# Router transposes of ten token pairs: from TensorE matmuls to a store, a permuted read-back and a VectorE transpose

## The chip, the cores and the metric

One core of a Trainium2 chip. The metric is the device time of one execution in microseconds (us), median over runs of the slowest (here the only) core.

## What is computed

A graph convolution followed by a mixture of experts, both with residuals, over 3327 tokens of 512 features:

```python
A = adj + eye
A_hat = A * rsqrt(A.sum(1))[:, None] * rsqrt(A.sum(1))[None, :]
x = x + elu((A_hat @ layernorm(x)) @ w)
n = layernorm(x)
g = softmax(relu(n @ gw1 + gb1) @ gw2 + gb2)
top_w, top_idx = top_k(g, 2); top_w = softmax(top_w)
for e in range(8):
    out += combine[:, e:e+1] * (gelu(n @ we1[e] + be1[e]) @ we2[e] + be2[e])
x = x + out
```

`gw1` is 512x256, `we1[e]` 512x1024, `we2[e]` 1024x512.

## The kernel before

Tokens are padded to 26 tiles of 128 rows. Every large matrix product is made of three matmuls (high x high, high x low, low x high), because each operand is split into a rounded fp32r part, made by ScalarE (ACT), and the rest, made by VectorE (DVE).

**First phase.** The first 26 units prepare the tiles: the projected rows `zs` stay in SBUF. The work is a list of 182 units (j, c): chunk c has four output tiles (the last, chunk 6, has two), j runs over the 26 source tiles. A unit loads a 128x512 block of the transposed adjacency (`load_unit`, SyncE, called SP), ACT splits it (`a_split`, L944), DVE makes the rest (`a_rest`, L1105), and TensorE (PE) does 4 x 3 matmuls of 512 columns (`unit`, L1520 to L1522), 2 x 3 in chunk 6. `a_raw`, `a_hi`, `a_lo` are rings of four (`RING`), so ACT and DVE run up to four units ahead of PE, and SP issues the load of unit u once `a_rest` of u-4 is done.

When a chunk closes, its four tiles are handled as two pairs (13 pairs, numbered p; 0 and 1 in chunk 0, and so on). A pair's work is spread over stages, each a unit after the last, that every engine runs in program order between the units: `neg`, `elu0`, `elu1`, `norm0`, `norm1`, `xt0`, `xt1`, `gate`, `logit`, `rank` (`STAGE`, `stage_at`, `events`). PE runs stage s after unit B+s, where B is the last unit of the chunk for its first pair and 12 units later for its second. ACT, DVE and POOL run it at their unit B+s+4 (`REACT`), that is about when PE has finished unit B+s-1. Chunk 5 has its stages 1.5 times and its pairs 6 units apart.

The stages that matter here, for tile q of pair p:

- `elu`, `norm` (DVE): residual, statistics, and the normalised row `x_n[:, q]` (L1139). `norm` waits for POOL's `norm2` (L681, L682), which also stores the row to `out`.
- `store_rows` (POOL, L688): stores `x_n` to the DRAM array `xln`, from which the experts gather later.
- `transpose_x` (PE, L1545 to L1558): four 128x128 fp32 transposes of `x_n` into PSUM bank 6 (`BG`), stages 4 and 5.
- `evac_xt` (ACT, L885) and `xt_rest` (DVE, L1144): bank 6 to `xt_hi`, `xt_lo`.
- `gate` (PE): 24 matmuls of 256 columns with the split `gw1`; `relu_gate` (ACT, L893); `logits` (PE, L1578); `experts` (DVE, L1154 to L1177, with two exponentials on ACT); `ranks` (PE); `slots` (DVE, L1184 to L1195); `scatter_lists` (POOL, L696): four indirect DMAs that put the tokens in the experts' lists.

`choose_early` (DVE) picks experts for the first steps after pairs 9 and 11 are counted (`KNOWN` = (10, 12)); `early_list` and `early_rows` (POOL) load them. SP loads the first expert's `we1` in four parts, one every three units from unit `w1_from`; the first part waits for PE to finish unit 159, because the buffer lies over a tile of `zs`.

**Second phase.** 33 steps of up to 256 rows: gathered rows are turned (the first five by PE, L1641, from columns `d:D:DC`; later ones by DVE's 32x32 block transpose, `turn_rows`, L1290, after gathers that put each quarter row on the partitions it needs), split, multiplied by `we1`, passed through gelu, multiplied by `we2`, and added to `out`. Between the first steps the last pair's router work is fitted in, and DVE computes the schedule of the remaining steps (`schedule_counts`, `schedule_large`, `schedule_small`), a chain of small dependent instructions between the `h_rest` (L1314) of step two.

Two queues matter for the order: every engine executes in program order, and an engine that waits in one stage holds everything behind it.

Of the kernel before, what the change touches and what calls it, by code (L numbers as in the profile page):

```python
# [22 lines left out]
F32 = mybir.dt.float32  # L23
# [8 lines left out]
P = 128  # L32
# [3 lines left out]
D = 512  # L36
# [75 lines left out]
def build(nc, x, adj, adj_t, w, gw1, gb1, gw2, gb2, we1, be1, we2, be2, out):  # L112
    ctx = ExitStack()
    with ctx:
# [160 lines left out]
        x_g = at("x_g", [P, 2, SJ, D], F32)  # L275
        assert arena[0] <= w_at
# [63 lines left out]
        xln_st = [sem(f"xln_st{i}") for i in range(2)]  # L340
        xt_ready = sem("xt_ready")
# [54 lines left out]
        KNOWN = (N_PAIR - 3, LAST)  # L396
        assert all(TOP_K * n * 2 * P - i * PICK * S_ROWS >= E * PICK * S_ROWS for i, n in enumerate(KNOWN))

# [31 lines left out]
        for p in range(N_PAIR):  # L430
# [6 lines left out]
                 "gate": 7, "logit": 9, "rank": 11}  # L437

        def stage_at(p, name):
            return pair_at[p] + int(STAGE[name] * spread[p])  # L440
# [5 lines left out]
        def events(stages, shift, pairs=LAST):  # L446

            found = {}
            for p in range(pairs):
                for name, fn in stages:  # L450
                    found.setdefault(stage_at(p, name) + shift, []).append((fn, p))
            return found
# [57 lines left out]
        def _(sp):  # L510
# [47 lines left out]
            sp.dma_start(gw1_raw[:, :, :], gw1.rearrange("(c p) n -> p c n", p=P)).then_inc(gw1_ld, 16)  # L558
            post = events([("elu0", load_pair_x)], RING, N_PAIR)
            w1_from = last_unit(NCH - 2) + 1 + w1_tile + RING  # L560
# [81 lines left out]
        def _(pool):  # L642
# [97 lines left out]
            def early_rows(p):  # L740

                pool.wait_ge(zero_st, 48)
                for q in range(2):
                    pool.wait_ge(xln_st[q], 16 * LAST)
                for s in range(PICK):
                    gather(step_of(s))
# [44 lines left out]
            for p in range(LAST):  # L791
                work.append((stage_at(p, "norm0") + REACT, 2, norm2, (p, 0)))
                work.append((stage_at(p, "norm1") + REACT, 2, norm2, (p, 1)))
                work.append((stage_at(p, "xt0") + REACT - 1, 3, store_rows, (p, 0)))
                work.append((stage_at(p, "xt1") + REACT - 1, 3, store_rows, (p, 1)))
                work.append((stage_at(p, "rank") + REACT, 4, scatter_lists, (p,)))
                if p == KNOWN[0] - 1:
                    work.append((stage_at(p, "rank") + REACT + 5, 5, early_list, (0,)))
                if p == LAST - 1:
                    work.append((stage_at(p, "xt1") + REACT - 1, 4, early_rows, (p,)))  # L800
# [26 lines left out]
            for q in range(2):  # L827
                pool.wait_ge(xln_st[q], 16 * N_PAIR)
# [34 lines left out]
        def _(act):  # L863
# [18 lines left out]

            def evac_xt(p, q):
                act.wait_ge(xt_ready, 2 * p + q + 1)
                act.activation(xt_hi[:, :, q * P:(q + 1) * P],  # L885
                               bank[router_bank(p)][:, :].rearrange("p (c n) -> p c n", c=DC),
                               ACT.Copy).then_inc(xt_hi_done, 1)
# [14 lines left out]
            def split_gw1(_):  # L902
# [3 lines left out]
            post = events([("elu0", lambda p: exp_neg(p, 0)), ("elu1", lambda p: exp_neg(p, 1)),  # L906
                           ("xt0", lambda p: evac_xt(p, 0)), ("xt1", lambda p: evac_xt(p, 1)),
# [160 lines left out]
        def _(dve):  # L1068
# [64 lines left out]
            def norm(p, q):  # L1133
                t = 2 * p + q
                dve.wait_ge(rstd2_done, t + 1)
                dve.wait_ge(mv2_done, t + 1)
                if p > 0:
                    dve.wait_ge(xln_st[q], 16 * p)
                dve.tensor_scalar(x_n[:, q, :], x_in[:, q, :], mv2[:, q, 0:1], rstd2[:, q, :],  # L1139
                                  ALU.subtract, ALU.mult).then_inc(xl_done, 1)  # L1140

# [62 lines left out]
            def choose_early(i):  # L1204
# [10 lines left out]
                for v in range(i):  # L1215
# [8 lines left out]
                           ("xt0", lambda p: xt_rest(p, 0)), ("xt1", lambda p: xt_rest(p, 1)),  # L1224
# [204 lines left out]
            def schedule_small():  # L1429
# [13 lines left out]
                link(dve.tensor_scalar(is_odd[:, :], odd_e[:, :], float(E - 1), None, ALU.is_le))  # L1443
                link(dve.tensor_tensor(odd_r[:, :], odd_r[:, :], s_b[:, N_LEFT:N_LOOK, 0], ALU.subtract))
# [43 lines left out]
            for m in range(4):  # L1488
                h_rest(one, m)
                w1_rest(two, m)  # L1490
                if m == 1:
                    slots(LAST)
            xe_rest(two)
# [8 lines left out]
            h_rest(two, 2)  # L1502
            schedule_small()
            h_rest(two, 3)
# [12 lines left out]
        def _(pe):  # L1517
# [27 lines left out]
            def transpose_x(p, q):  # L1545
                t = 2 * p + q
                pe.wait_ge(xl_done, t + 1)
                if t == 0:
                    pe.wait_ge(nt_lo_done, NT)
                elif t == 2 * LAST:  # L1550
                    pe.wait_ge(bank_read, NT)
                else:
                    pe.wait_ge(xt_lo_done, t)
                if p > 0:
                    pe.wait_ge(g_done, GC * p)
                for d in range(DC):
                    last = pe.transpose(bank[router_bank(p)][:, d * P:(d + 1) * P], x_n[:, q, d * P:(d + 1) * P],  # L1557
                                        ident[:, :])  # L1558
# [230 lines left out]
```

## Time and profile before

| | |
|---|---|
| median of 3 runs | 1308.14 us (1305.1 to 1309.99) |
| profiled execution, its own time | 1303.33 us |
| its span, first to last instruction | 1301.7 us |
| TensorE clock granted, mean | 0.999 of 2.4 GHz |
| busy: PE, DVE, ACT, POOL | 98%, 68%, 56%, 44% of the span |

The profile is of one execution. A line such as L1557 is a line of the kernel. PEld is the load of the stationary operand, which overlaps PE. Matmuls are pipelined: a row's duration is longer than the distance to the next start, and the distance is what a matmul costs.

### The profile page before, as it was taken

How to read it: one execution, taken by the hardware profiler on the slowest of the kernel's cores; microseconds unless marked ns; L12 is line 12 of the kernel's file. 1: busy time of each engine (PE TensorE's matmuls, PEld its weight loads, DVE VectorE, ACT ScalarE, POOL GpSimd, SP SyncE). 2: the span in 40 equal slices, each digit the busy share in tenths (PEclk: the TensorE clock that was granted, in tenths of full speed). 3: DMA queues.
4: the chain of work that ended last, by engine and by line, in shares of the span. 5: the costliest groups of instructions: out<-in, count | busy, mean ns of one | idle time of the engine just before them, and what ended most of it. 6: DMA issues, size and time to landing. Idle time of an engine off the chain costs nothing.

```text
span 1301.7 us, 22530 instructions
## 1 busy us (share of the span) xinstructions
PE 1275.9 (98%) x7435; PEld 1109.5 (85%) x7435; DVE 890.7 (68%) x1622; ACT 731.9 (56%) x1180; POOL 569.2 (44%) x641
## 2 busy tenths in 40 slices
PE   6999999999999999999999999999999999999997
PEld 5888888888888888878888898998899998888996
DVE  6555455554455544566776877988879789797985
ACT  6888742322323323233653776767667766776863
POOL 3334232211222112223433564766657665675751
PEclk9999999999999999999999999999999999999999
DMA  9999955444554444547734867566672786862331
GB/s 353 404 384 394 322 194 144 106 120 119 134 140 116 109 130 125 137 114 226 228 51 117 271 178 213 157 175 201 189 191 61 197 256 171 272 187 56 65 63 27
DMA packets 146517, 231.01 MB, mean 177 GB/s; under 512 B 39520, under 2 KB 78176, under 8 KB 146448
## 3 DMA queue, kind: packets, MB, share of 16 engines
q1 hardware_dynamic: 122016, 175.54, 43.7%
q0 software_dynamic: 24432, 54.59, 17.1%
q8 instruction: 38, 0.62, 0.2%
q14 instruction: 31, 0.25, 0.1%
HBM read 257.83 MB, written 30.96 MB: 222 GB/s over the span
## 4 chain that ended last, share of the span: by engine, by line
PE 89%; DVE 4%; issue 2%; DMA 2%; POOL 1%; ACT 1%; SPq 0%; POOLq 0%; DVEq 0%; ACTq 0%
PE bank L1520 29%; PE bank L1522 28%; PE bank L1521 28%; POOL x_g L726 1%; PE bank L1557 1%; PE bank L1578 1%; PE bank L1529 1%; DMA row_in<-adj_in 1%; DMA w_raw<-we_in 1%; DMA x_g<-xln,row_x 0%; DVE w_lo L1269 0%; PE bank L1671 0%; DVE h_lo L1314 0%; POOL out_rows L813 0%; ACT w_hi L969 0%
## 5 line engine op out<-in xcount | busy, mean ns | idle before, releaser
L1520 PE MATMUL bank<-zs,a_hi 128*128 128x512 f32 x676 | 268.2, 397 | 0.7 <-DVE a_lo L1105 0.7
L1522 PE MATMUL bank<-zs,a_lo 128*128 128x512 f32 x676 | 264.1, 391 | 0.0
L1521 PE MATMUL bank<-zs,a_hi 128*128 128x512 f32 x676 | 263.2, 389 | 0.0
L726 POOL DMA_INDIRECT x_g<-xln,row_x x196 | 226.9, 1158 | 75.1 <-issue 49.3
L1520 PE MATMUL bank<-xe_hi,w_hi 128*128 128x256 f32 x832 | 232.4, 279 | 1.0 <-DVE xe_lo L1282 0.6
L1522 PE MATMUL bank<-xe_hi,w_lo 128*128 128x256 f32 x832 | 229.9, 276 | 0.0
L1521 PE MATMUL bank<-xe_lo,w_hi 128*128 128x256 f32 x832 | 229.9, 276 | 0.0
L1105 DVE TENSOR_TENSOR a_lo<-a_raw,a_hi 128x512 fp32r<-128x512 f32 (+1 forms) x182 | 116.9, 648 | 123.0 <-ACT a_hi L944 122.1
L944 ACT ACTIVATE a_hi<-a_raw 128x512 fp32r<-128x512 f32 (+1 forms) x182 | 108.6, 597 | 154.7 <-PE bank L1522 137.6
L1520 PE MATMUL bank<-w_hi,h_hi 128*128 128x512 f32 x472 | 185.9, 394 | 2.8 <-DVE h_lo L1314 2.8
L979 ACT ACTIVATE w_hi<-w_raw 128x1024 fp32r<-128x1024 f32 x124 | 129.6, 1059 | 99.8 <-PE bank L1522 93.3
L1522 PE MATMUL bank<-w_hi,h_lo 128*128 128x512 f32 x472 | 184.0, 390 | 0.0
L1521 PE MATMUL bank<-w_lo,h_hi 128*128 128x512 f32 x472 | 183.9, 390 | 0.0
L696 POOL DMA_INDIRECT lists<-pay,slot x52 | 57.2, 1100 | 289.0 <-DVE base L1195 276.8
L1275 DVE TENSOR_TENSOR w_lo<-w_raw,w_hi 128x1024 fp32r<-128x1024 f32 x124 | 149.7, 1222 | 39.5 <-ACT w_hi L979 39.0
L1269 DVE TENSOR_TENSOR w_lo<-w_raw,w_hi 128x1024 fp32r<-128x1024 f32 x124 | 149.8, 1216 | 22.7 <-ACT w_hi L969 22.7
L813 POOL DMA_INDIRECT out_rows<-y_sb,list_r x51 | 97.1, 1905 | 141.2 <-DVE y_sb L1310 133.3
L1520 PEld LDWEIGHTS bank<-xe_hi,w_hi 128*128 128x128 f32 x832 | 156.2, 188 | 1.8 <-DVE xe_lo L1282 1.1
L1521 PEld LDWEIGHTS bank<-xe_lo,w_hi 128*128 128x128 f32 x832 | 156.3, 188 | 0.0
L1522 PEld LDWEIGHTS bank<-xe_hi,w_lo 128*128 128x128 f32 x832 | 156.3, 188 | 0.0
L1522 PEld LDWEIGHTS bank<-zs,a_lo 128*128 128x128 f32 x676 | 126.8, 188 | 27.6
L1520 PEld LDWEIGHTS bank<-zs,a_hi 128*128 128x128 f32 x676 | 127.0, 188 | 25.6 <-DVE a_lo L1105 0.7
(224 smaller groups left out, 2291.6 us busy)
## 6 DMA issues: line engine op xcount, KB each, us to landing
w_raw<-we_in SPq DMA_DIRECT2D x248, 512.0 KB
row_in<-adj_in SPq DMA_DIRECT2D x52, 832.0 KB, 6.9
a_raw<-adj_t_in SPq DMA_DIRECT2D x156, 256.0 KB, 3.1
x_in<-x_in SPq DMA_DIRECT2D x52, 256.0 KB, 4.8
be_sb<-be_in POOLq DMA_DIRECT2D x31, 256.0 KB, 6.1
out_rows<-x_in POOLq DMA_DIRECT2D x26, 256.0 KB, 4.0
xln<-x_n POOLq DMA_DIRECT2D x26, 256.0 KB, 4.7
a_raw<-adj_t_in SPq DMA_DIRECT2D x26, 128.0 KB, 3.8
```

The source lines that it names most:

```text
L696: pool.indirect_dma_start(out=lists[:, :], out_offset=bass.IndirectOffsetOnAxis(ap=slot[:, p % 2, q, k:k + 1].bitcast(U32), axis=0), in_=p ...
L726: pool.indirect_dma_start(out=x_g[:, b, jj, g * PW:(g + 1) * PW], out_offset=None, in_=xln_part[:, :], in_offset=bass.IndirectOffsetOnAxis ...
L813: pool.indirect_dma_start(out=out[:, :], out_offset=bass.IndirectOffsetOnAxis(ap=tokens[:, jj, 0:1].bitcast(U32), axis=0), in_=y_sb[:, st. ...
L944: act.activation(a_hi[:, u % RING, 0:n], a_raw[:, u % RING, 0:n], ACT.Copy).then_inc(a_hi_done, 1)
L979: act.activation(w2_hi[:, 2 * m:2 * m + 2, :], w2_raw[:, 2 * m:2 * m + 2, :], ACT.Copy).then_inc(w2_hi_done, 1)
L1105: dve.tensor_tensor(a_lo[:, u % RING, 0:n], a_raw[:, u % RING, 0:n], a_hi[:, u % RING, 0:n].bitcast(F32), ALU.subtract).then_inc(a_lo_done, 1)
L1269: dve.tensor_tensor(w1_lo[:, :, m * 256:(m + 1) * 256], w1_raw[:, :, m * 256:(m + 1) * 256], w1_hi[:, :, m * 256:(m + 1) * 256].bitcast(F3 ...
L1275: dve.tensor_tensor(w2_lo[:, 2 * m:2 * m + 2, :], w2_raw[:, 2 * m:2 * m + 2, :], w2_hi[:, 2 * m:2 * m + 2, :].bitcast(F32), ALU.subtract). ...
L1520: pe.matmul(dst, a_h, b_h, start=start, stop=False)
L1521: pe.matmul(dst, a_h, b_l, start=False, stop=False)
L1522: return pe.matmul(dst, a_l, b_h, start=False, stop=stop)
L1529: last = pe.transpose(bank[BN + j % 2][:, d * P:(d + 1) * P], x_n[:, j % 2, d * P:(d + 1) * P], ident[:, :])
```

## The change

For pairs 0 to 9 (`TURNED` = 10) the PE transposes of the router are gone. ACT stores each normalised tile to `xln` on its own DMA queue (in place of POOL's store), waits for it, and loads it back with four DMAs into `x_p`, so that quarter b of the row lies on partitions 32b to 32b+31. DVE turns it by 32x32 blocks into bank 6. These pairs get a stage table of their own: `store` 3 and 4, `back` 5 and 6, `turn0` 6, `xt0` and `turn1` 7, `xt1` 8, and gate, logit, rank at 9, 11, 13 instead of 7, 9, 11. The feature order of the turned rows is (p c), so `gw1` is loaded in that order, and the PE transposes that remain (pairs 10 to 12) read `x_n[:, q, d:D:DC]`.

Beside it: `w1_from` moves by four units (RING); `slots` of the last pair moves ahead of `w1_rest(two, 1)`; the schedule's first nine instructions of `schedule_small` become `schedule_odd`, and `h_rest(two, 3)` stands between the two.

```diff
+        x_p = over("x_p", [P, 2, D], F32, nt_at)
+        xt_st = [sem(f"xt_st{i}") for i in range(2)]
+        xp_ld = [sem(f"xp_ld{i}") for i in range(2)]
+        TURNED = KNOWN[0]
+        STAGE_TURNED = {**STAGE, "store0": 3, "store1": 4, "back0": 5, "back1": 6, "turn0": 6, "xt0": 7, "turn1": 7, "xt1": 8, "gate": 9, "logit": 11, "rank": 13}
-            return pair_at[p] + int(STAGE[name] * spread[p])
+            return pair_at[p] + int((STAGE_TURNED if p < TURNED else STAGE)[name] * spread[p])
+                    if name not in STAGE and p >= TURNED:
+                        continue
-            sp.dma_start(gw1_raw[:, :, :], gw1.rearrange("(c p) n -> p c n", p=P)).then_inc(gw1_ld, 16)
+            sp.dma_start(gw1_raw[:, :, :], gw1.rearrange("(p c) n -> p c n", p=P)).then_inc(gw1_ld, 16)
-            w1_from = last_unit(NCH - 2) + 1 + w1_tile + RING
+            w1_from = last_unit(NCH - 2) + 1 + w1_tile + 2 * RING
...
+                pool.wait_ge(xt_ready, 2 * TURNED)
                 for q in range(2):
-                    pool.wait_ge(xln_st[q], 16 * LAST)
+                    pool.wait_ge(xt_st[q], 16 * TURNED)
+                    pool.wait_ge(xln_st[q], 16 * (LAST - TURNED))
...
-                work.append((stage_at(p, "xt0") + REACT - 1, 3, store_rows, (p, 0)))
-                work.append((stage_at(p, "xt1") + REACT - 1, 3, store_rows, (p, 1)))
+                if p >= TURNED:
+                    work.append((stage_at(p, "xt0") + REACT - 1, 3, store_rows, (p, 0)))
+                    work.append((stage_at(p, "xt1") + REACT - 1, 3, store_rows, (p, 1)))
...
+            def store_turned(p, q):
+                t = 2 * p + q
+                act.wait_ge(xl_done, t + 1)
+                act.dma_start(xln[t * P:(t + 1) * P, :], x_n[:, q, :]).then_inc(xt_st[q], 16)
+
+            def load_turned(p, q):
+
+                t = 2 * p + q
+                act.wait_ge(xt_st[q], 16 * (p + 1))
+                if p > 0:
+                    act.wait_ge(xt_ready, t - 1)
+                for b in range(PLANES):
+                    act.dma_start(x_p[b * PP:(b + 1) * PP, q, :].rearrange("y (g w) -> y g w", g=PLANES),
+                                  xln[t * P:(t + 1) * P, b * PW:(b + 1) * PW]
+                                  .rearrange("(g y) w -> y g w", y=PP)).then_inc(xp_ld[q], 16)
...
+                           ("store0", lambda p: store_turned(p, 0)), ("store1", lambda p: store_turned(p, 1)),
+                           ("back0", lambda p: load_turned(p, 0)), ("back1", lambda p: load_turned(p, 1)),
...
+            def turn_x(p, q):
+
+                t = 2 * p + q
+                dve.wait_ge(xp_ld[q], 16 * PLANES * (p + 1))
+                if t == 0:
+                    dve.wait_ge(nt_lo_done, NT)
+                else:
+                    dve.wait_ge(xt_lo_done, t)
+                if p > 0:
+                    dve.wait_ge(g_done, GC * p)
+                dve.transpose(bank[BG][:, :].rearrange("p (c g y) -> p g c y", c=DC, g=PLANES),
+                              x_p[:, q, :].rearrange("p (g x c) -> p g c x", g=PLANES, c=DC)).then_inc(xt_ready, 1)
...
-                           ("xt0", lambda p: xt_rest(p, 0)), ("xt1", lambda p: xt_rest(p, 1)),
+                           ("turn0", lambda p: turn_x(p, 0)), ("xt0", lambda p: xt_rest(p, 0)),
+                           ("turn1", lambda p: turn_x(p, 1)), ("xt1", lambda p: xt_rest(p, 1)),
...
-            def schedule_small():
+            def schedule_odd():
...
+            def schedule_small():
+
...
                 h_rest(one, m)
-                w1_rest(two, m)
                 if m == 1:
                     slots(LAST)
+                w1_rest(two, m)
...
             h_rest(two, 2)
+            schedule_odd()
+            h_rest(two, 3)
             schedule_small()
-            h_rest(two, 3)
...
+                if p < TURNED:
+                    return
-                    last = pe.transpose(bank[router_bank(p)][:, d * P:(d + 1) * P], x_n[:, q, d * P:(d + 1) * P],
-                                        ident[:, :])
+                    last = pe.transpose(bank[router_bank(p)][:, d * P:(d + 1) * P], x_n[:, q, d:D:DC], ident[:, :])
```

## Rows read from the trace of the kernel before

**Rows 1.** The page, part 1: busy us, share of the span, instructions

```profile
PE 1275.9 (98%) x7435; PEld 1109.5 (85%) x7435; DVE 890.7 (68%) x1622; ACT 731.9 (56%) x1180; POOL 569.2 (44%) x641
```

**Rows 2.** By stretch: length, busy PE, PEld, DVE, ACT, POOL, clock, DMA share, GB/s

```profile
160.00:560.00 400.00, 399.96 (x1990) 335.38 (x1989) 208.14 (x555) 128.69 (x233) 94.09 (x123) 1.00 0.49 130
```

**Rows 3.** Timeline of PE, pair 0: start us, us, line, operation, tiles, shape, count

```profile
177.52 0.39 PE L1520 MATMUL bank<-zs,a_hi 128*128 128x512 f32 x1
...
180.24 0.60 PE L1557 MATMUL bank<-ident,x_n 128*128 128x128 f32 x4
...
180.91 0.39 PE L1521 MATMUL bank<-zs,a_hi 128*128 128x512 f32 x1
...
197.71 0.95 PE L1578 MATMUL bank<-gw_sb,g_t 128*128 128x8 f32 x8
```

**Rows 4.** The instructions of L1290: ns min/median/max, first and last start

```profile
L1290 DVE STREAM_TRANSPOSE bank<-x_g x49: 1048/1100/1121, 733.7 to 1269.7; 128x512 f32<-128x512 f32 x49
```

**Rows 5.** The chain that ended last, about 1139 us: start us, us, what

```profile
1138.65 0.38 SPq L612
1139.12 0.38 SPq L612
```

**Rows 6.** DMA issues, 160 to 560 us: count, KB each, median us to landing

```profile
a_raw<-adj_t_in SPq DMA_DIRECT2D x126, 256.0 KB, 2.8
x_in<-x_in SPq DMA_DIRECT2D x20, 256.0 KB, 3.8
```

**Rows 7.** The tile xln, 160 to 560 us: its DMAs (POOL's stores) to landing

```profile
DMA to landing us min/median/max: 3.0/4.5/6.0
```

**Rows 8.** Timeline of DVE, end of pair 0 and start of pair 1

```profile
198.70 0.18 DVE L1154 TENSOR_TENSOR lg<-bank,gb_sb 128x16 f32<-128x16 f32 x1 [2.10 <-PE bank L1578]
...
204.39 0.17 DVE L1184 TENSOR_TENSOR rb<-bank,base 128x16 f32<-128x16 f32 x1
...
205.84 0.69 DVE L1105 TENSOR_TENSOR a_lo<-a_raw,a_hi 128x512 fp32r<-128x512 f32 x1
206.45 0.75 DVE L1112 TENSOR_SCALAR e_neg<-y_raw 128x512 f32<-128x512 f32 x2
...
208.54 0.69 DVE L1126 SCALAR_TENSOR_TENSOR y_raw<-e_neg,y_raw 128x512 f32<-128x512 f32 x1
...
213.71 0.55 DVE L1139 TENSOR_SCALAR x_n<-x_in,mv,rstd 128x512 f32<-128x512 f32 x1
```

**Rows 9.** Timeline of POOL after pair 0's slots

```profile
206.10 1.35 POOL L696 DMA_INDIRECT lists<-pay,slot  x1 [25.82 <-DVE base L1195]
...
211.35 0.20 POOL L681 TENSOR_TENSOR pk<-mv,ln_add 128x1 f32<-128x1 f32 x1
...
212.51 0.63 POOL L683 DMA_DIRECT2D out_rows<-x_in  x1
```

**Rows 10.** Waits of PE, 560 to 720 us: total us, times, longest

```profile
PE bank L1557 <- issue: 1.8, 1, 1.8
PE bank L1520 <- DVE h_lo L1314: 1.6, 1, 1.6
PE bank L1641 <- DVE base L1195: 0.9, 1, 0.9
```

**Rows 11.** Waits of SP's queue: total us, times, longest

```profile
SPq L569 <- PE bank L1522: 3.2, 2, 2.8
```

**Rows 12.** Timeline of DVE: the last pair's slots, and the schedule in step two

```profile
661.98 1.22 DVE L1269 TENSOR_TENSOR w_lo<-w_raw,w_hi 128x1024 fp32r<-128x1024 f32 x1 [0.26 <-ACT w_hi L969]
...
695.03 0.17 DVE L1444 TENSOR_TENSOR odd_r<-odd_r,s_b 128x7 f32<-128x7 f32 x1
...
697.71 0.68 DVE L1314 TENSOR_TENSOR h_lo<-bank,h_hi 128x512 fp32r<-128x512 f32 x1
```

**Rows 13.** PE weight loads by tile, x_n and x_g: ns min/median/max, first and last start

```profile
L1557 PEld LDWEIGHTS bank<-ident,x_n x80: 138/139/140, 180.0 to 544.2; 128*128 128x128 f32 x80
L1641 PEld LDWEIGHTS bank<-ident,x_g x40: 195/209/219, 620.3 to 713.1; 128*128 128x128 f32 x40
```

More of the change, by code:

```diff
@@ L827, in _ @@
             for q in range(2):
-                pool.wait_ge(xln_st[q], 16 * N_PAIR)
+                pool.wait_ge(xln_st[q], 16 * (N_PAIR - TURNED))
             for s in range(PICK, EARLY):
@@ L1136, in norm @@
                 dve.wait_ge(mv2_done, t + 1)
-                if p > 0:
-                    dve.wait_ge(xln_st[q], 16 * p)
+                if p > TURNED:
+                    dve.wait_ge(xln_st[q], 16 * (p - TURNED))
+                elif p > 0:
+                    dve.wait_ge(xt_st[q], 16 * p)
                 dve.tensor_scalar(x_n[:, q, :], x_in[:, q, :], mv2[:, q, 0:1], rstd2[:, q, :],
                                   ALU.subtract, ALU.mult).then_inc(xl_done, 1)
+            def turn_x(p, q):
[9 more added lines that the diff above has]
+                              x_p[:, q, :].rearrange("p (g x c) -> p g c x", g=PLANES, c=DC)).then_inc(xt_ready, 1)
             def xt_rest(p, q):
@@ L1546, in transpose_x @@
                 t = 2 * p + q
+                if p < TURNED:
+                    return
                 pe.wait_ge(xl_done, t + 1)
-                if t == 0:
-                    pe.wait_ge(nt_lo_done, NT)
-                elif t == 2 * LAST:
+                if t == 2 * LAST:
                     pe.wait_ge(bank_read, NT)
@@ L1553, in transpose_x @@
                     pe.wait_ge(xt_lo_done, t)
-                if p > 0:
-                    pe.wait_ge(g_done, GC * p)
+                pe.wait_ge(g_done, GC * p)
                 for d in range(DC):
-                    last = pe.transpose(bank[router_bank(p)][:, d * P:(d + 1) * P], x_n[:, q, d * P:(d + 1) * P],
-                                        ident[:, :])
+                    last = pe.transpose(bank[router_bank(p)][:, d * P:(d + 1) * P], x_n[:, q, d:D:DC], ident[:, :])
                 last.then_inc(xt_ready, 1)
```

## The prediction

> **What bounds it now.** I read the page's busy times first: PE is busy 1275.9 of the 1301.7 us of the span [rows 1]. A share that high can hide stages with another limit, so next the busy times by stretch. From 160 to 560 us, where the ten pairs run, PE is busy 399.96 of 400 us at the full 2.4 GHz (clock 1.00), DVE 208 and ACT 129 [rows 2]: no wait ends last there, PE's own work does. What leaves PE's queue there shortens the run by its whole distance on PE, as long as the engines behind it still deliver in time. Third, PE's list of waits just after that stretch, for the edits at the end (below).
>
> The sum is made against the profiled execution (1303.33 us, span 1301.7); the median of the runs is 1308.14, 4.8 higher, and the gain is taken off that. A measurement of this kernel can tell about 0.5%, 6.5 us, from no change.
>
> **What is removed: 8.9 us.** Twelve unit matmuls lie between the starts at 177.52 and 180.24, so one costs 2.72 / 12 = 0.227 us and a unit 2.72. The four transposes and the matmul behind them take from 180.24 to 180.91, so a tile's transposes cost 0.67 - 0.227 = 0.44 us [rows 3]. Ten pairs are 20 tiles: 20 x 0.443 = 8.9 us. All of it is on the path.
>
> **What is added, off PE.** Per tile DVE does one block transpose, 1.10 us by the same operation in the second phase [rows 4]; 22 us in all, in DVE's 192 idle us. ACT issues five DMAs; SP's issues of 128 pieces start 0.47 us apart [rows 5], so 2.4 us per tile, 47 in all, against 271 idle us. POOL loses 20 stores, which nobody waited for. The cover for all this is the ring: ACT and DVE run up to four units, 10.9 us, ahead of PE. If it is used up, PE waits; the first place is the gate, whose xt_lo now hangs on two DMA trips in a row.
>
> **Does xt_lo come before the gate?** Call S the time from a store's issue to its landing, L that of the last of the four loads. Neither is in the trace. Nearest for S are POOL's stores of the same 256 KB, 3.0 / 4.5 / 6.0 us [rows 7]; nearest for L are SP's loads of 256 KB, 2.8 us one at a time, 3.8 two at a time [rows 6]. I take L = 2.8 (pieces 0.47 us apart, the last only 64 KB) and S = 3.5, between POOL's minimum and median, since the adjacency loads on a hardware queue land sooner than POOL's stores. Both ends stay for the range.
>
> Time zero is when PE has finished unit B; the gate falls due at unit B+9, 9 x 2.72 = 24.5.
>
> *First pair of a chunk*: nothing new stands ahead of its norm, so I take when it is done from pair 1 before the change. PE starts the logits at 197.71 after unit B-3; they hold it some 0.8 of their 0.95, three units follow, so zero is at 206.7 [rows 3]; norm0 ends at 213.71 + 0.55 [rows 8], 7.5 after zero. ACT reaches stage 5 only at 11.5 (four units and a split of 0.6), and finds the store landed for S up to 3.9. It issues four, splits when unit B+5 is done (13.6), and starts its last issue for q = 1 at 15.6; that lands L later, turn 1.1, ACT's copy and DVE's rest 1.3 (two of the 0.69 of a_lo, the same shape): ready at 18.1 + L = 20.9. No stall up to L = 6.4.
>
> *Second pair* (five of the ten): the new rank stage, 13, of the first pair falls into this pair's elu0, so slots and POOL's scatter run ahead of it. The logits now follow unit B-1, so from there to zero PE needs 0.8 + 2.72; experts start 1.0 after the logits do (198.70 to 197.71), at -2.6. Experts and two a_rest take 204.39 - 198.70 = 5.7, of which one a_rest (0.6) is not yet due; neg 0.75, two a_rest 1.2: slots start near 3.8 and last 1.45 (204.39 to 205.84): 5.25. DVE's two elu and the a_rest between take 5.2 (208.54 to 213.71): free at 10.4. But POOL starts its four scatters 0.26 after slots and is busy with them 5.25 us (206.10 to 211.35), then needs 1.16 for the rstd that norm0 waits for [rows 9]: 5.25 + 0.26 + 5.25 + 1.16 = 11.9, norm0 done at 12.5. ACT waits in store0 until then, with its splits behind it; the a_lo that this delays are due 2 us later or more. Then: store lands 12.5 + S, fourth issue starts 1.4 later, lands L later, turn 1.1, a_rest 0.6, xt_rest of q = 0 0.6, turn of q = 1 1.1, ACT's copy and DVE's rest 1.3, and some 0.2 of semaphores: ready at 18.8 + S + L. So PE waits max(0, S + L - 5.7) at each of five gates; with 3.5 + 2.8 that is 0.6, **3.0 us** in all. Behind such a wait stand only units whose a_lo are ready.
>
> The Trainium skill ("DMA: Bandwidth & Descriptors", section on the anatomy of one DMA) puts a DMA at about 2.0 us fixed, mostly the receipt of the write, plus its bytes at 436 GB/s: an estimate from it is S = 2.6 and L = 2.2, no wait at any gate, and a sum of 1296.4. The trace has longer times for the same sizes.
>
> **Edits at the end.** (a) w1_from: SP waited 2.8 us for unit 159 with adjacency loads behind it [rows 11]; the late block held ACT's copy of xt_hi of pair 10, xt_lo came late and PE waited 1.8 us before pair 10's second transposes [rows 10]. That wait goes, but slots of pair 9 and choose_early now come two units later, right ahead of pair 10, and DVE is some 1.2 us behind; late next is the same xt_lo, by about 0.7. Between 0 and 1.8 I take 1.1. The four loads go out four half-size units, 5.4 us, later, which their use leaves room for. (b) slots of the last pair before w1_rest: route_done comes one w_lo (1.2 us, [rows 12]) earlier, PE's 0.9 us wait for base goes. (c) schedule_odd: h_rest(two, 3) runs at 695.03, where the first instruction after the nine starts, instead of 697.71 [rows 12]; PE's wait of 1.6 us goes, less 0.1 because xe_lo of step three is ready only then: 1.5. The schedule is 0.6 us later; step four's rows and weights have several us. (d) 24 remaining transposes read strided columns: weight loads of 209 ns for 139 [rows 13], between 0 (overlapped) and 24 x 0.07 = 1.7; I take -0.7. gw1's order changes only its load, long before its use: nothing; were it late, it would cost only pair 0's gate.
>
> **Sum**: 8.9 - 3.0 + 1.1 + 0.9 + 1.5 - 0.7 = 8.7 us. 1303.3 becomes 1294.6; on the median 1308.1 becomes **1299.4**.
>
> **Rivals.**
> 1. *The gates of the second pairs come late and eat the gain.* Place and price as above: 5 us for each us of S + L over 5.7. Without stalls the gain is 11.7, so the sign turns at S + L = 8.0. With 4.5 + 3.8, both medians of the trace, the wait is 2.6 per gate, 13 in all: 1309.4, no change. Slower by over 0.5% needs S + L above 9.4; POOL's longest store 6.0 with 3.8 gives 9.8, 20.5 us lost: 1316.9. For: two trips in series, ACT in order, the scatter ahead of norm2. Against: a hardware queue, small loads. Chance 0.26.
> 2. *DVE becomes the bound*: the turns and the waits for x_p delay a_lo beyond the ring. Were each 1.10 us turn on the path, 22 us come in for 11.7 that go: 1318.4. Against: DVE idles half the stretch. Chance 0.03. The Trainium skill ("VectorE: DVE Perf Modes", "Rules for kernel authors") says to transpose 128x128 on TensorE where PSUM is the target, as it is here; by that the move is a loss. The stretch's busy times [rows 2] speak against it, since the engine that is spared is the full one.
> 3. *The transposes' time is not given back*, because units wait for something else as soon as PE is faster. Only the edits at the end remain, 2.8: 1305.3. Against: ACT and DVE are half idle. Chance 0.05.
>
> **How the numbers follow.** Forecast 0.66, its own range 1295 (no stall, 1.8 from (a), no cost of (d)) to 1301.5; rivals 0.26, 0.03, 0.05. Faster by over 0.5% (below 1301.6): the forecast, 0.66. Rival 1 I split 0.19 to no change and 0.07 to slower. So same 0.24, slower 0.10. Range 1294 to 1309: the forecast and most of rival 1 with both medians.
>
> **What would show it.** Right: no L1557 before 560 us; PE still busy all of that stretch, which is 9 us shorter; PE's waits list xt_lo at five gates, under 1 us each, at pairs 1, 3, 5, 7, 9 and none at the others; the three waits of rows 10 gone or small. Wrong: xt_lo waits over 2 us, stores or loads landing later than 4.5 and 3.8 us, PE waiting for a_lo in the middle of a chunk, or a step of the second phase waiting for lists or weights.

## The result, and the profile after the change

The changed kernel takes **1315.87 us** (median of 13 runs, 1312.79 to 1329.09) where the kernel before, on the same chip, takes 1305.36 (13 runs, 1303.49 to 1309.99). The ratio is 1.0087, with a 95% interval of 1.0066 to 1.0109: slower by 11.4 us (8.6 to 14.2). The prediction was 1299.4 on 1308.1, a ratio of 0.993, and its range ended at 1309. The sign was wrong.

The profiled execution took 1314.69 us, its span is 1312.9. The page's busy times and the stretch in which the ten pairs run answer to [rows 1, 2]:

```profile
PE 1274.3 (97%) x7355; PEld 1107.6 (84%) x7355; DVE 910.4 (69%) x1642; ACT 732.5 (56%) x1180; POOL 561.4 (43%) x621
```

The windows view of the changed kernel; the columns are those of [rows 2]. The three short windows are explained below.

```profile
160.00:560.00 400.00, 385.92 (x1850) 322.55 (x1849) 221.75 (x562) 125.34 (x225) 81.22 (x103) 0.99 0.54 139
318.00:324.00 6.00, 6.00 (x31) 5.73 (x32) 0.52 (x1) 1.35 (x3) 0.00 (x0) 0.72 0.32 87
402.00:408.00 6.00, 5.86 (x31) 5.56 (x31) 0.76 (x3) 1.36 (x3) 0.00 (x0) 0.72 0.32 87
484.00:490.00 6.00, 3.98 (x22) 3.98 (x23) 2.48 (x4) 1.11 (x2) 0.00 (x0) 0.72 0.41 123
```

PE did lose the 80 transposes (7435 instructions became 7355), but in the stretch where it was busy 399.96 of 400 us it now is busy 385.92. PE's waits over the whole span (total us, times, longest) say for what, and the timeline of PE says where up to pair 9's gate (start, duration, instruction, and in brackets the idle time before it and what ended it):

```profile
PE bank L1567 <- DVE xt_lo L1187: 15.8, 6, 3.3
...
PE bank L1567 <- DVE a_lo L1133: 2.1, 3, 1.1
```

```profile
234.36 0.39 PE L1567 MATMUL bank<-xt_hi,gw_hi 128*128 128x256 f32 x1 [3.29 <-DVE xt_lo L1187]
311.80 0.50 PE L1567 MATMUL bank<-zs,a_hi 128*128 128x512 f32 x1 [1.09 <-DVE a_lo L1133]
317.98 0.39 PE L1567 MATMUL bank<-xt_hi,gw_hi 128*128 128x256 f32 x1 [3.17 <-DVE xt_lo L1187]
396.22 0.50 PE L1567 MATMUL bank<-zs,a_hi 128*128 128x512 f32 x1 [0.39 <-DVE a_lo L1133]
402.14 0.39 PE L1567 MATMUL bank<-xt_hi,gw_hi 128*128 128x256 f32 x1 [2.90 <-DVE xt_lo L1187]
486.02 0.58 PE L1567 MATMUL bank<-xt_hi,gw_hi 128*128 128x256 f32 x1 [3.24 <-DVE xt_lo L1187]
569.08 0.39 PE L1567 MATMUL bank<-xt_hi,gw_hi 128*128 128x256 f32 x1 [2.73 <-DVE xt_lo L1187]
```

These are the gates of the five second pairs, 1, 3, 5, 7 and 9, and twice the unit before one. No first pair stalls. These five waits for xt_lo add up to 15.33 us, the two for a_lo to 1.48 (the sixth and the third of the list come later in the run): 16.8 in all, where the prediction had 3.0. Right behind three of the stalls the granted clock is at half (1.2 of 2.4 GHz): a window of 6 us with a mean of 0.72 gives PE's work of 4.3 us, so each costs 6 x 0.28 = 1.7, and the three 5.0. The account of the two profiled executions is then: 11.7 gained if no gate stalls, 16.8 lost in waits, 5.0 at half clock, 10.1 slower; the profiles differ by 11.4.

Now the chain in front of such a gate. POOL and DVE at pair 1:

```profile
211.64 1.35 POOL L703 DMA_INDIRECT lists<-pay,slot  x1 [32.05 <-DVE base L1238]
...
216.05 0.96 POOL L703 DMA_INDIRECT lists<-pay,slot  x1 [0.30 <-issue]
...
217.31 0.57 POOL L689 TENSOR_TENSOR rstd<-pk,ln_pow 128x1 f32<-128x1 f32 x1
217.86 0.73 POOL L690 DMA_DIRECT2D out_rows<-x_in  x1
```

```profile
217.92 0.55 DVE L1169 TENSOR_SCALAR x_n<-x_in,mv,rstd 128x512 f32<-128x512 f32 x1 [1.33 <-POOL rstd L689]
...
227.15 0.69 DVE L1133 TENSOR_TENSOR a_lo<-a_raw,a_hi 128x512 fp32r<-128x512 f32 x1 [4.97 <-ACT a_hi L972]
229.31 1.10 DVE L1182 STREAM_TRANSPOSE bank<-x_p 128x512 f32<-128x512 f32 x1 [1.48 <-DMA x_p<-xln]
```

As the prediction has it, POOL issues the four scatters of pair 0's lists ahead of pair 1's rstd, DVE waits for that, and the x_n store goes out at 218.5. Then the trip takes longer than it was priced. The DMA issues view gives, as in [rows 6], a count, the KB of one and the median time from issue to landing; first for the whole stretch, then for the trips of pair 1 (214 to 230 us) and pair 3 (295 to 315):

```profile
out_rows<-x_in POOLq DMA_DIRECT2D x20, 256.0 KB, 5.6
xln<-x_n ACTq DMA_DIRECT2D x20, 256.0 KB, 5.3
```

```profile
xln<-x_n ACTq DMA_DIRECT2D x2, 256.0 KB, 5.9
x_p<-xln ACTq DMA_DIRECT2D x8, 64.0 KB, 3.2
lists<-pay,slot POOLq DMA_INDIRECT x3, 6.4
...
xln<-x_n ACTq DMA_DIRECT2D x2, 256.0 KB, 7.2
x_p<-xln ACTq DMA_DIRECT2D x8, 64.0 KB, 3.1
lists<-pay,slot POOLq DMA_INDIRECT x4, 6.6
```

The same view over each of the five pairs gives S and L, here the medians over a pair's two stores and eight loads. The prediction's formula, stall = S + L - 5.7, can be read against PE's timeline:

| pair | S | L | S + L - 5.7 | stalls measured |
|---|---|---|---|---|
| 1 | 5.9 | 3.2 | 3.4 | 3.29 |
| 3 | 7.2 | 3.1 | 4.6 | 1.09 + 3.17 |
| 5 | 6.4 | 2.8 | 3.5 | 0.39 + 2.90 |
| 7 | 5.6 | 3.1 | 3.0 | 3.24 |
| 9 | 4.7 | 3.7 | 2.7 | 2.73 |

With these medians the formula holds to 0.35 us. With S and L as the prediction defines them, the first store (4.3 to 7.3 us) and the last load of its tile, it gives 3.8, 5.0, 3.7, 3.3 and 3.4, up to 0.75 too much. So place and mechanism are those of rival 1; what was wrong is S, 3.5 where 4.7 to 7.2 came. Why S is that long is what the experiments had to find.

### The profile page after: what moved, and what is told of

Same layout as the page of the kernel before. It is cut to its first block, busy times and chain, and to the rows that moved or that the text cites. A ratio compares the mean times of both kernels' runs of the same rounds, so it can differ in the third digit from the quotient of the medians.

```text
span 1312.9 us, 22491 instructions
## 1 busy us (share of the span) xinstructions
PE 1274.3 (97%) x7355; PEld 1107.6 (84%) x7355; DVE 910.4 (69%) x1642; ACT 732.5 (56%) x1180; POOL 561.4 (43%) x621
## 4 chain that ended last, share of the span: by engine, by line
PE 49%; DVE 3%; issue 2%; POOL 1%; DMA 1%; SPq 0%; ACT 0%; POOLq 0%; DVEq 0%
PE bank L1567 16%; PE bank L1568 16%; PE bank L1569 16%; POOL x_g L733 1%; DMA x_g<-xln,row_x 1%; DMA w_raw<-we_in 0%; DVE w_lo L1313 0%; PE bank L1716 0%; PE bank L1686 0%; POOL out_rows L823 0%; PE bank L1623 0%; PE bank L1603 0%; POOL be_sb L710 0%; DVE bank L1334 0%; DVE a_lo L1133 0%
## 5 line engine op out<-in xcount | busy, mean ns | idle before, releaser
L733 POOL DMA_INDIRECT x_g<-xln,row_x x196 | 231.9, 1183 | 75.2 <-issue 50.2
L703 POOL DMA_INDIRECT lists<-pay,slot x52 | 60.4, 1162 | 344.9 <-DVE base L1238 332.7
```

Source lines behind the costliest of these rows:

```text
L703: pool.indirect_dma_start(out=lists[:, :], out_offset=bass.IndirectOffsetOnAxis(ap=slot[:, p % 2, q, k:k + 1].bitcast(U32), axis=0), in_=p ...
L733: pool.indirect_dma_start(out=x_g[:, b, jj, g * PW:(g + 1) * PW], out_offset=None, in_=xln_part[:, :], in_offset=bass.IndirectOffsetOnAxis ...
```

## The experiments

Four questions: are the edits at the end to blame; do the late gates hold all of the loss; is the half clock a loss of its own; and what makes the store long. Ratios are to the kernel before on the same chip; the changed kernel stands at 1.0087. Line numbers shift by some lines where an edit adds any.

**e1_tail: the edits at the end alone**, in the kernel before.

```diff
-w1_from = last_unit(NCH - 2) + 1 + w1_tile + RING
+w1_from = last_unit(NCH - 2) + 1 + w1_tile + 2 * RING
...
-                w1_rest(two, m)
                 if m == 1:
                     slots(LAST)
+                w1_rest(two, m)
...
             h_rest(two, 2)
-            schedule_small()
+            schedule_odd()
             h_rest(two, 3)
+            schedule_small()
```

> The kernel before with the edits at the end alone: w1_from four units later, slots of the last pair before w1_rest, schedule split around h_rest(two, 3); no turned tiles, no strided transposes. By the prediction's terms (a), (b), (c): 1.1 + 0.9 + 1.5 = 3.5 us faster than before, a ratio of 0.997. If these edits are what made the changed kernel slower: 3 to 10 us slower, a ratio above 1.002.

Measured: 1301.81 us, ratio 0.9972 (0.9961 to 0.9984), 3.7 us faster against 3.5 forecast. PE's waits from 560 to 730 us show the exchange: the 1.8 before pair 10's transposes and the 0.9 for base of [rows 10] are gone, a wait of 1.1 for mask has come.

```profile
PE bank L1523 <- DVE h_lo L1314: 1.6, 1, 1.6
PE bank L1590 <- DVE mask L1173: 1.1, 1, 1.1
```

The h_lo row is not the old one: that stall, before 698.54, is gone, and one of the same size stands before 720.17, one step later. In the changed kernel neither is there. The edits at the end are not to blame.

**e2_gate10: the gate of turned pairs one unit later**, in the changed kernel.

```diff
-... "xt1": 8, "gate": 9, "logit": 11, "rank": 13}
+... "xt1": 8, "gate": 10, "logit": 11, "rank": 13}
```

> The changed kernel with the gate of the turned pairs one unit (2.72 us) later, nothing else. Theory of the late gate: the five stalls at the second pairs' gates (3.29, 1.09 + 3.17, 0.39 + 2.90, 3.24, 2.73) shrink to 0.6 or less each, the three stretches at half clock go with them, and of the 21.9 us (16.8 of waits, 5.1 of half clock) some 18 to 20 come back: 13 us below 1315.9 at least, a ratio to before of 0.991 to 0.998. Rival, the added work slows ACT and DVE as such: the waits move to a_lo and the time stays within 4 us of the changed kernel, ratio 1.005 to 1.01.

Measured: 1298.09 us, ratio 0.994 (0.9925 to 0.9955), 19 us better than the changed kernel. The loss lies at those gates. The stalls of pair 3 that are left:

```profile
308.31 0.50 PE L1567 MATMUL bank<-zs,a_hi 128*128 128x512 f32 x1 [1.42 <-DVE a_lo L1133]
...
314.84 0.39 PE L1567 MATMUL bank<-xt_hi,gw_hi 128*128 128x256 f32 x1 [0.30 <-DVE xt_lo L1187]
```

In all 1.2 us for xt_lo at four gates and 2.6 for a_lo, no half clock in the stretch. The waits for a_lo come from ACT, which stands in back0 until the store has landed, with its splits behind it: at pair 3 the store goes out at 297.04, the loads follow at 304.63, and the next split starts at 306.90 after 6.92 us in which ACT was idle. A later gate doesn't touch those.

**e3_scatter: POOL's scatters behind both norm2 of the next pair**, gate at stage 9.

```diff
-work.append((stage_at(p, "rank") + REACT, 4, scatter_lists, (p,)))
+work.append((stage_at(p, "rank") + REACT + (2 if p < TURNED else 0), 4, scatter_lists, (p,)))
```

> The changed kernel with the scatters of a turned pair's lists put behind both norm2 of the next pair in POOL's order, gate back at stage 9. If the second pair's norm is late because POOL scatters ahead of the rstd, the norm0 of second pairs comes 1.5 to 5 us earlier (217.9 becomes 213 to 216 for pair 1), and with it store, loads and gate: the stalls of about 3.3 us fall to 0 to 1.8 each and the time by 8 to 20 us, ratio 0.993 to 1.003. If DVE's elu and the landing of stores set it instead, under 1 us of each stall goes and the ratio stays above 1.005.

Measured: 1305.97 us, ratio 1.000 (0.9988 to 1.0012): about half of the way. The norm of pair 1 comes at 216.4 instead of 217.9, now set by DVE's elu. The stalls are 1.22, 3.34, 1.87, 2.20 and 0.81. What had not been expected is in the DMA issues of pair 1 and pair 3 (214 to 230, 295 to 315):

```profile
xln<-x_n ACTq DMA_DIRECT2D x2, 256.0 KB, 2.9
x_p<-xln ACTq DMA_DIRECT2D x8, 64.0 KB, 5.3
lists<-pay,slot POOLq DMA_INDIRECT x4, 5.5
...
xln<-x_n ACTq DMA_DIRECT2D x2, 256.0 KB, 2.7
x_p<-xln ACTq DMA_DIRECT2D x8, 64.0 KB, 5.2
lists<-pay,slot POOLq DMA_INDIRECT x4, 7.3
```

The store now lands in under 3 us, and the loads that fetch it back, beside which the scatters now run, take 5.3 for 3.2. The scatters and the long trip go together. But the norm, and with it the store, also came 1.5 us earlier here, so that this run alone doesn't show which of the two made the store short; e10_scat9_gate10 and e12_scat_wait_gate10 below settle it.

**e4_dummy: PE kept busy while it waits**, gate and scatters as in the changed kernel.

```diff
             def gate(p):
+                if p % 2 and p < TURNED:
+                    for _ in range(14):
+                        pe.matmul(bank[BS][:, 128:512], zs[:, 0, 0, 0:128], zs[:, 0, 0, 0:384], start=True, stop=True)
                 pe.wait_ge(xt_lo_done, 2 * p + 2)
```

> The changed kernel with 14 matmuls of 384 columns, about 2.4 us of PE in all, ahead of the gate's wait of the five second pairs; they write columns of bank 7 that nothing reads. The wait for xt_lo ends at the same time as without them, so PE's idle time at each gate falls from about 3.3 to under 1.5 us and nothing else changes. If the half clock after pairs 3, 5 and 7 follows from PE standing idle there, it goes, and the time falls by about 5 us: ratio 1.004 to 1.006. If the half clock comes from something else, the time stays: ratio 1.008 to 1.010, and the windows still show 0.7 to 0.8.

Measured: 1312.59 us, ratio 1.0054 (1.004 to 1.0068), 4.3 us better although no data comes earlier. The windows behind the gates of pairs 3 and 5, and the gates themselves:

```profile
318.00:324.00 6.00, 6.00 (x38) 5.37 (x37) 0.69 (x1) 1.93 (x4) 0.00 (x0) 1.00 0.30 86
400.00:406.00 6.00, 5.87 (x37) 5.36 (x38) 1.37 (x3) 1.36 (x3) 0.00 (x0) 1.00 0.33 90
```

```profile
317.43 0.39 PE L1567 MATMUL bank<-xt_hi,gw_hi 128*128 128x256 f32 x1 [0.69 <-DVE xt_lo L1187]
...
400.13 0.39 PE L1567 MATMUL bank<-xt_hi,gw_hi 128*128 128x256 f32 x1 [0.44 <-DVE xt_lo L1187]
```

The gate of pair 3 starts at 317.43 for 317.98, so the wait ends within 0.6 us of where it did; the clock stays at 1.00 (0.72 before), and pair 5's gate follows 82.7 us later instead of 84.2. The half clock followed from PE's standing still, and is a loss of its own.

**e5_outlate: POOL's output store after the x_n store has landed.** The rival cause of the long store: POOL stores 256 KB of x_in at the very moment at which ACT stores x_n.

```diff
+                if p >= TURNED:
+                    store_out(p, q)
+            def store_out(p, q):
+                t = 2 * p + q
+                if p < TURNED:
+                    pool.wait_ge(xt_st[q], 16 * (p + 1))
                 pool.dma_start(out[t * P:(t + 1) * P, :], x_in[:, q, :]).then_inc(x1_st[q], 16)
...
+                if p < TURNED:
+                    work.append((stage_at(p, "back0") + REACT, 3, store_out, (p, 0)))
+                    work.append((stage_at(p, "back1") + REACT, 3, store_out, (p, 1)))
```

> The changed kernel with one thing moved: POOL's store of a turned pair's x_in to the output goes out only when the x_n store of the same tile has landed, instead of with the rstd, at the same moment as that store. If the stores take long (5.3 us by the median, up to 7.4 at second pairs) because the two 256 KB stores of a tile collide, the landing falls to 3 to 4.5 us, the stalls at the five gates each by 1 to 3 us, and the time by 6 to 15 us: ratio 0.997 to 1.004. If the adjacency loads or the DMA path itself make the store long, the landing stays above 5 and the ratio at 1.006 to 1.011.

Measured: 1315.63 us, ratio 1.007 (1.0045 to 1.0095). As the cause of the loss the rival falls. The DMA issues of pair 1, with the output store out of the way:

```profile
xln<-x_n ACTq DMA_DIRECT2D x2, 256.0 KB, 5.9
...
out_rows<-x_in POOLq DMA_DIRECT2D x2, 256.0 KB, 3.4
```

At the five second pairs S is 5.9, 6.9, 5.9, 4.4 and 4.5, hardly less than it was. The median over all pairs did fall, from 5.3 to 4.2, because the first pairs' stores got shorter (by 0.2 to 1.6 us at pairs 2, 4, 6 and 8), and nobody waits for those. So the two stores do cost each other something, but not what the second pairs lose.

**e6_both and e7_all: later gate and late scatters; the same with late output stores** (the edits above together).

> The changed kernel with the gate of turned pairs one unit later and the scatters behind both norm2 of the next pair. What is left with the later gate alone is 1.2 us of xt_lo waits at four gates and 2.6 us of a_lo waits before them. By the late gate these xt_lo waits go, and those for a_lo too if it is the late norm that holds ACT: 1294 to 1296.5, ratio 0.990 to 0.993. If nothing but the gate's place matters: no change against the later gate alone, ratio 0.994.

Measured: 1292.69 us, ratio 0.9891 (0.9865 to 0.9917). Of the waits left by the later gate, 0.15 us remain up to 560:

```profile
160.00:560.00 400.00, 399.82 (x1950) 335.18 (x1949) 231.21 (x592) 131.16 (x238) 83.05 (x103) 1.00 0.54 145
```

PE is as full as before the change, with DVE at 231 us of 400.

> The later gate, the late scatters and the late output stores together. If the collision of stores holds ACT in back0 and so makes PE wait for a_lo: none of these waits is left and the time is that of the removed transposes and the edits at the end in full, 8.9 - 0.7 + 2.8 to 3.5 = 11 to 11.7 us below before: ratio 0.991. If the collision is not the cause: as with the gate and the scatters alone, within 0.001.

Measured: 1295.87 us, ratio 0.9914 (0.9883 to 0.9946): not better, and three gates wait 1.00, 1.22 and 1.28 us again. The output stores now go out beside the loads, whose median over the stretch is 4.6 us for 4.0. The time is inside the expectation's 0.991, but its reason fell: with the scatters moved, the collision of stores held nobody.

**e8_stride: all 104 transposes strided**, in the kernel before.

```diff
-x_n[:, q, d * P:(d + 1) * P],
+x_n[:, q, d:D:DC],
...
-gw1.rearrange("(c p) n -> p c n", p=P)
+gw1.rearrange("(p c) n -> p c n", p=P)
```

> The kernel before with strided transposes alone: all 104 transposes of x_n read every fourth column, and gw1 is loaded in the order that goes with it; nothing is turned. Term (d) took 0.7 us for 24 such transposes, 3.0 us for 104 (ratio 1.0023). Were the longer weight load on the path in full, 104 x 0.07 = 7.3 us (ratio 1.0056); were it hidden, 1.000. Were the new order of the gw1 load a cost of its own, PE would wait for gw_lo at the gate of pair 0, some us more.

Measured: 1306.82 us, ratio 1.0008 (0.9992 to 1.0023): 1 us for 104, which the interval (-1.0 to 3.0) doesn't tell from nothing. The weight loads are longer, as in [rows 13], by 7.2 us in all, and most of that does not show in the time:

```profile
L1557 PEld LDWEIGHTS bank<-ident,x_n x104: 195/208/260, 180.0 to 643.2; 128*128 128x128 f32 x104
```

No wait for gw_lo came: the order of gw1 costs nothing.

**e9_scat9 and e10_scat9_gate10: scatters nine stages later**, without and with the later gate.

```diff
-work.append((stage_at(p, "rank") + REACT, 4, scatter_lists, (p,)))
+work.append((stage_at(p, "rank") + REACT + (9 if p < TURNED - 1 else 2 if p < TURNED else 0), 4, scatter_lists, (p,)))
```

> The changed kernel, gate at stage 9, with the scatters of turned pairs nine stages after rank instead of at rank, so that they run neither beside a tile's store nor beside the loads that fetch it back (the last turned pair: two stages after). Theory: the scatters' small packets take the DMA path and add about 3 us to whichever trip they meet: with them at rank the second pairs' stores took 4.7 to 7.2 us and the loads 2.8 to 3.7, with them behind norm2 the stores 2.6 to 3.0 and the loads 4.5 to 5.7. Here both are short (2.6 to 3.0 and 2.8 to 3.7): S + L is 5.4 to 6.7 and norm0 1.5 us earlier, so the five stalls fall to 0 to 0.5 each, none is followed by half clock, and the time is 1292 to 1296, ratio 0.990 to 0.993. Rival, the sum of store and loads stays what it was because the adjacency loads fill the path: stalls of 1 to 2 us remain as with the scatters behind norm2, ratio 0.998 to 1.001.

Measured: 1308.78 us, ratio 1.0019 (1.0007 to 1.003): the expectation failed. The scatters of pairs 0 and 1 in POOL's timeline (ns min, median, max; first and last start):

```profile
L703 POOL DMA_INDIRECT lists<-pay,slot x8: 954/974/1090, 220.2 to 265.1; - x8
```

They run at 220.2, beside the loads of pair 1, where e3_scatter had them at 219.0; in both runs that is 2.0 us after pair 1's first store goes out. A stage sets only their order on POOL, and POOL has nothing else to do there. Worse, the second pairs' scatters now run beside the next first pair's loads (L 5.0 to 6.3 there), and three first pairs stall too, by 0.78, 0.55 and 1.89 us. It is the same finding again (medians of a pair): stores of 2.5 to 3.1 us at all pairs, and loads of 4.3 to 6.3 at all but pair 0, which has no scatters beside it (3.3).

> The same with the gate one unit later as well. By the theory nothing is left to gain there: the same time as with the scatters alone moved, within 0.002, and about that of the later gate with the scatters behind norm2 (0.989). By the rival the later gate is still worth 8 us.

Measured: 1293.47 us, ratio 0.9914 (0.9901 to 0.9927), no stall in the stretch. The later gate is worth 14 us by the ratios, since the scatters had not left the loads.

**e11_scat_wait and e12_scat_wait_gate10: scatters after the loads have landed**, by a wait; without and with the later gate.

```diff
             def scatter_lists(p):
                 pool.wait_ge(route_done, p + 1)
+                if p % 2 == 0 and p + 1 < TURNED:
+                    for q in range(2):
+                        pool.wait_ge(xp_ld[q], 16 * PLANES * (p + 2))
...
-work.append((stage_at(p, "rank") + REACT, 4, scatter_lists, (p,)))
+work.append((stage_at(p, "rank") + REACT + (2 if p % 2 == 0 and p < TURNED else 0), 4, scatter_lists, (p,)))
```

> The changed kernel, gate at stage 9, with the scatters of a first pair's lists behind both norm2 of the second pair in POOL's order and waiting there until the loads of the second pair have landed. So far the scatters always met one of the two trips: nine stages later in POOL's order they still ran at once, at 220.2, beside the loads, because POOL goes on as soon as its semaphores let it. Here they can meet neither. Theory: at second pairs S falls to 2.6 to 3.0 and L to 2.8 to 3.5 at the same time, S + L is 5.4 to 6.5 instead of 8.4 to 10.3, norm0 comes 1.5 us earlier, the five stalls fall to 0 to 0.5 us each, none is followed by half clock, and the time is 1292 to 1296: ratio 0.990 to 0.993. Rival, the adjacency loads make the trips long whatever POOL does: S + L stays above 7.5 and the ratio above 0.997.

Measured: 1294.72 us, ratio **0.9916** (0.9903 to 0.993), with the gate where the change had put it. The DMA issues of pairs 1 and 3:

```profile
xln<-x_n ACTq DMA_DIRECT2D x2, 256.0 KB, 2.6
x_p<-xln ACTq DMA_DIRECT2D x8, 64.0 KB, 4.5
...
xln<-x_n ACTq DMA_DIRECT2D x2, 256.0 KB, 3.0
x_p<-xln ACTq DMA_DIRECT2D x8, 64.0 KB, 3.9
```

and the three gates that still wait:

```profile
231.35 0.39 PE L1570 MATMUL bank<-xt_hi,gw_hi 128*128 128x256 f32 x1 [0.48 <-DVE xt_lo L1190]
469.23 0.39 PE L1570 MATMUL bank<-xt_hi,gw_hi 128*128 128x256 f32 x1 [0.88 <-DVE xt_lo L1190]
548.55 0.39 PE L1570 MATMUL bank<-xt_hi,gw_hi 128*128 128x256 f32 x1 [0.24 <-DVE xt_lo L1190]
```

S + L is 7.1, 6.9, 6.5, 6.9 and 6.8 at the five pairs, against 8.4 to 10.3. The loads did not get as short as expected (3.5 to 4.5, not 2.8 to 3.5), yet with the norm 1.6 us earlier the formula's bound of 5.7 has become 7.3, and 16.8 us of waits have become 1.6. This is the whole loss, undone by moving four small DMAs per chunk in time. Two effects of the scatters are in it: ahead of norm2 they make the norm late, and beside a trip they make the trip long.

> The same with the gate one unit later. By the theory it adds nothing: the same time within 0.002, and that of the kernels with the later gate and the scatters moved (0.989 to 0.991). By the rival it is worth 5 us or more.

Measured: **1291.47 us**, ratio **0.9887** (0.9872 to 0.9902), no stall in the stretch. That is 3.8 us from the kernel without the later gate by the ratios, more than the 2.6 of the expectation, and the two intervals just fail to meet; 1.6 us of it are the waits above, the rest isn't settled. With e6_both it is the fastest version measured: 14.8 us below the kernel before, 26 below the changed one.

e10_scat9_gate10 and e12_scat_wait_gate10 also answer the question that e3_scatter left. At first pairs the norm doesn't wait for scatters, and the stores of pair 4 go out at 334.6 and 335.3, in two kernels without a stall whose pair 1 stores at 216.6 and 217.2: at the same point of the chunk. What differs is where the scatters of pair 3 stand. In e12 they are issued ahead of pair 4's store (the last at 330.8, landing 8.0 us later), in e10 behind it (the first at 336.6). The issues of pair 4, first e10, then e12:

```profile
xln<-x_n ACTq DMA_DIRECT2D x2, 256.0 KB, 2.8
...
xln<-x_n ACTq DMA_DIRECT2D x2, 256.0 KB, 5.8
```

At pairs 2, 6 and 8 it is 2.8, 2.7 and 2.8 against 4.7, 4.6 and 4.6. The store goes out at the same point in both, so the scatters in flight are what lengthens it.

## Why the prediction was wrong

**What held.** The transposes cost about what the prediction says: the kernels without stalls (e6_both, e10_scat9_gate10, e12_scat_wait_gate10) are 11.2 to 14.8 us below before, against 11.7 by the sum without waits. The edits at the end gave 3.7 for 3.5, so that this much of the gain of those kernels is not the transposes'. The first pairs took no stall. POOL's scatter ahead of norm2 was seen and priced rightly: at pair 1 norm0 is done 12.3 after zero for 12.5 (zero at 206.2, x_n done at 218.47), and PE's stalls follow S + L - 5.7 as closely as the table shows. DVE did not become the bound, rival 2: its 231 busy us of 400 in e6_both leave PE full. The rule of the Trainium skill that goes with that rival ("VectorE: DVE Perf Modes", "Rules for kernel authors": transpose on TensorE where PSUM is the target) names a loss, and the change as made is one (1.0087), but by the trips and not by DVE. With the tiles turned on DVE and the trips kept clear the ratio is 0.989, where the edits at the end alone give 0.997: here the rule does not hold.

**What failed first is one term**, "I take ... S = 3.5, between POOL's minimum and median, since the adjacency loads on a hardware queue land sooner than POOL's stores". Measured: 4.7 to 7.2 at second pairs. The steps before it had the reason in hand and did not use it. The prediction has POOL's four scatters end at 10.8 and the store go out at 12.5, and charges the scatters with POOL's time alone. They also lengthen what is under way beside them: with them in front of the store it takes 4.7 to 7.2 us, with them behind it 2.6 to 3.0, and then the loads beside them take 4.5 to 5.7 (e3_scatter); with them after both, S + L is 6.5 to 7.1 (e11_scat_wait).

The price stood in the trace of the kernel before. "Neither is in the trace", says the prediction, and goes by [rows 7], whose stores go out later, at xt0. But [rows 9] shows another store of the same 256 KB, `out_rows<-x_in`, issued at 212.51 right behind the rstd that norm0 waits for, by the prediction's own times 0.6 us ahead of the new x_n store. The DMA issues view of the kernel before gives its time to landing, here at pair 1 (212 to 213.5 us) and at pair 2 (255.5 to 257):

```profile
out_rows<-x_in POOLq DMA_DIRECT2D x1, 256.0 KB, 5.6
...
out_rows<-x_in POOLq DMA_DIRECT2D x1, 256.0 KB, 2.6
```

The first store of each second pair, behind the four scatters, took 5.6, 6.8, 4.7, 5.3 and 4.8 us; that of each first pair, with no scatter in flight, 2.6, 2.6, 2.8, 2.5 and 2.5. With 5.4, the mean of the former, for S and the prediction's own L of 2.8 the formula gives 2.5 us per gate, 12.7 in all, and so no change.

The Trainium skill's estimate in the prediction ("DMA: Bandwidth & Descriptors", anatomy of one DMA) was S = 2.6. The section is on DMAs that GpSimd issues, these were ACT's; with the scatters away the trace agrees with it all the same, 2.6 to 3.0 by the medians (in e11_scat_wait 2.1 for the first store of a second pair, 3.2 to 4.0 for its other), and the first pairs' 2.5 to 2.8 above stood in the trace already. Its L of 2.2 some single loads reach (2.1 us at the least at a second pair), but not the median of a second pair's eight, 2.5 at the least (e4_dummy, pair 3). The same page of the Trainium skill, in its section on issuing engines not being separate DMA queues, says that transfers started by different engines end on the same 16 DMA engines and interleave. The measurements agree in that ACT's store pays for POOL's scatters; whether it is these engines that they hold, no run shows. The prediction's argument against rival 1, "a hardware queue, small loads", needed the opposite.

**Two terms were put at nothing.** The prediction lets PE wait at the gate alone: the a_lo that ACT's wait in store0 delays "are due 2 us later or more", and "Behind such a wait stand only units whose a_lo are ready". With stores of 7.2 and 6.4 us ACT stood in back0 with its splits behind it, and at pairs 3 and 5 PE waited 1.09 and 0.39 us for a_lo one unit ahead of the gate. And PE's standing still cost 5.0 us more at half clock, which e4_dummy shows to be apart from the waits: it gave 4.3 back.

**Small terms.** (d) was taken at 0.7; 104 strided transposes cost 1 us (-1.0 to 3.0 by the interval), so 24 cost about 0.2, if anything. (c) moved its wait one step on in e1_tail, and in the changed kernel that wait is not there either.

**The chances.** Rival 1 had its place, its price and the point at which it decides right, and named S + L above 9.4 as what it needed for slower by over 0.5%; three of the five pairs come near or over that, the half clock did the rest. It got 0.26, of it 0.07 for slower, because S was judged by which queue carries the store and by its size, not by what else is in flight when it goes out. The order of POOL's work, which the same text had written out, named it.

**Left open.** What the scatters occupy, DMA engines or memory, no run tells; nor why the loads of second pairs stay at 3.5 to 4.5 us with the scatters gone. Adjacency loads and the other tile's store run beside them, and neither was taken away.

## What to carry to other kernels

A transfer that comes onto the critical path is priced by what is in flight when it goes out, not by the median of its kind: list the DMAs of all queues in its few microseconds, small indirect ones above all, and look for a transfer that already goes out at that place. Moving such DMAs out of the window (11 us better than before, for a change that was 11 slower) took a wait on a semaphore; a place seven stages later in the order of an engine that was idle there moved the first pairs' scatters by nothing (e9_scat9 against e3_scatter). And where two trips in series meet a deadline, one unit of slack at the deadline is the cheaper cure: it alone was worth 19 us here.

## What the runs showed of the hardware

- A scatter of 128 list rows of 8 bytes moves 1 KB, yet with four of them in flight a 256 KB store took 4.7 to 7.2 us for 2.6 to 3.0 (the changed kernel against e11_scat_wait), and loads of 64 KB that go out at the same point of the chunk 4.5 to 5.7 for 3.5 to 4.5 (e3_scatter against e11_scat_wait). Here bytes did not tell what a DMA costs its neighbours.
- In the stretch of the ten pairs the granted clock fell to half right behind stalls of PE, not behind each: in the changed kernel behind 3.17, 2.90 and 3.24 us, not behind 3.29 and 2.73. The shortest with it in that stretch of any of these kernels was 2.20 us (e3_scatter). Later in the run it came behind 1.89 us (e8_stride, at 586.03) and 1.77 us (e2_gate10, at 1070.72), and not behind 2.20 (e7_all, at 1070.87). So the length of a stall alone does not tell whether the clock falls. In the changed kernel each time cost 1.7 us, on top of the stall.
- Reading every fourth column lengthens a transpose's weight load from 139 to 208 ns, but 104 of them lengthened the kernel by 1 us, -1.0 to 3.0 by the interval (e8_stride).
